# Attention over a graph's edges: kept rows times exponents on ScalarE, chunk by chunk, in place of VectorE

**Trace summary.** How to read it: one execution, slowest core, us unless ns; L and a number is a source line. 1 busy time by engine, 2 the same in 40 slices (tenths; PEclk the granted TensorE clock), 3 DMA queues, 4 the chain that set the end, 5 groups by cost and what they waited for, 6 DMA issues and landing times. The chain is left out here.

```text
span 7138.0 us, 161715 instructions
## 1 busy us (share of the span) xinstructions
PE 5757.1 (81%) x53590; PEld 4911.3 (69%) x53590; DVE 4489.7 (63%) x14253; ACT 2859.8 (40%) x7313; POOL 4557.5 (64%) x5026
## 2 busy tenths in 40 slices
PE   5888888888836666666666669999879999999995
PEld 5777777777736666666666647665568888888885
DVE  6555555555555555555555599887666666666666
ACT  4777777777623333333333336666410000000000
POOL 5777777777657777777777613221167666666773
PEclk8999999999957777676666679999889999999997
DMA  2222222222221111111111100000021111111111
GB/s 62 60 59 59 60 57 60 59 57 58 48 43 26 26 26 26 26 26 26 26 26 26 23 1 1 1 0 1 0 47 42 39 41 41 40 40 41 41 39 28
DMA packets 313540, 250.99 MB, mean 35 GB/s; under 512 B 181215, under 2 KB 207920, under 8 KB 313136
## 3 DMA queue, kind: packets, MB, share of 16 engines
q0 software_dynamic: 135168, 139.49, 11.8%
q1 hardware_dynamic: 178292, 110.49, 5.8%
HBM read 244.77 MB, written 4.86 MB: 35 GB/s over the span
## 5 line engine op out<-in xcount | busy, mean ns | idle before, releaser
L504 POOL DMA_INDIRECT xg<-table,idx x2848 | 2864.5, 1006 | 1153.1 <-issue 912.6
L623 PE MATMUL wide<-split,match 128*128 128x192 bf16 x14112 | 1999.6, 252 | 261.9 <-DVE xg L636 261.9
L504 POOL DMA_INDIRECT xg<-in_x,idx x1376 | 1441.1, 1047 | 433.5 <-issue 399.0
L623 PEld LDWEIGHTS wide<-split,match 128*128 128x128 bf16 x14112 | 1264.2, 100 | 528.4 <-issue 501.4
L623 PE MATMUL bank<-split,match 128*128 128x192 bf16 x9408 | 1582.7, 251 | 0.0
L604 DVE TENSOR_SCALAR match<-tile_key 128x512 bf16<-128x512 bf16 (+1 forms) x4716 | 1277.6, 337 | 25.8 <-PE bank L623 13.3
L1037 PE MATMUL bank<-hot,msg 128*65 128x80 f32 x3136 | 469.7, 343 | 648.6 <-DVE msg L1161 648.6
L1037 PEld LDWEIGHTS bank<-hot,msg 128*65 128x65 f32 x3136 | 423.2, 229 | 678.0 <-DVE msg L1161 678.0
L623 PEld LDWEIGHTS bank<-split,match 128*128 128x128 bf16 x9408 | 872.0, 100 | 4.1
L1535 ACT ACTIVATE msg<-msg 128x512 f32<-128x512 f32 x196 | 123.4, 630 | 1732.7 <-DVE msg L1575 1732.7
L1334 ACT CAST counts<-bank 128x400 bf16<-128x400 f32 (+3 forms) x784 | 595.2, 763 | 386.6 <-PE bank L1289 385.4
(11 more groups left out here) (267 smaller groups left out, 8852.1 us busy)
## 6 DMA issues: line engine op xcount, KB each, us to landing
attr<-in_edge_attr SPq DMA_DIRECT2D x196, 256.0 KB
xg<-table,idx POOLq DMA_INDIRECT x2848
xg<-in_x,idx POOLq DMA_INDIRECT x1376
src_b<-in_src_looked_up SPq DMA_DIRECT2D x49, 384.0 KB
src_b<-in_src_looked_up SPq DMA_DIRECT2D x49, 256.0 KB
attr<-in_edge_attr SPq DMA_DIRECT2D x196, 64.0 KB
idx<-in_src SPq DMA_DIRECT2D x588, 4.0 KB
si_all<-si_row SPq DMA_DIRECT2D x1, 3136.0 KB, 11.9
```

The lines of the kernel that those rows point to most:

```text
L504: nc.gpsimd.indirect_dma_start(xg[:, r, c, 0:D + (layer == 1)], None, table[layer][:, :], bass.IndirectOffsetOnAxis(ap=idx[:, r, c:c + 1], ...
L623: last = nc.tensor.matmul(self.at[c], self.match[:, j % 2, t - PIECES[j][0], c * P:(c + 1) * P], self.split[:, t].rearrange("p k d -> p (k ...
```

**Timings so far.**

| what | value |
|---|---|
| time, median of 3 (lowest to highest) | 7138.31 us (7137.24 to 7139.45) |
| the profiled execution's own time | 7139.8 us |
| its span in the profile | 7138.0 us |
| attention layer, 600 us from 3000 us on: GpSimd busy | 460.17 us |
| the same stretch: TensorE matmul busy, granted clock | 413.54 us, 0.69 |
| the same stretch: VectorE busy | 324.92 us |
| the same stretch: ScalarE busy | 222.24 us |

**Task.**

```python
s_i = x @ w_i
s_j = x @ w_j
e = jax.nn.leaky_relu(s_i[ei] + s_j[ej], LEAKY_SLOPE)
emax = jax.ops.segment_max(e, ei, num_segments=n)
ex = jnp.exp(e - emax[ei])
denom = jax.ops.segment_sum(ex, ei, num_segments=n)
alpha = ex / denom[ei]
out = jax.ops.segment_sum(alpha[:, None] * x[ej], ei, num_segments=n)
return jax.nn.relu(out)
```

**Patch.** Per group of edges, VectorE no longer copies the exponents to the message's 65th column and no longer multiplies the kept rows with the exponents. ScalarE does both: one copy of 8 elements, then eight activations of 64 elements, each scaled by one column of the exponents. They stand between the second exponential and the masks in ScalarE's program. VectorE keeps the rescaling of the sums.

```diff
                     @block.scalar
                     def _(act):
-                        def exps(n):
+                        def exps(n, r):
+                            q = r % 2
                             act.wait_ge(S["factor_in"], n + 1)
                             need(act, S["scaled"], n)
                             nc.scalar.activation(fac[:, :], drop[:, :], ACT.Exp).then_inc(S["factor_done"], 1)
                             act.wait_ge(S["exp_in"], n + 1)
                             need(act, S["msg_done"], n)
                             nc.scalar.activation(ex[:, :], ec[:, :], ACT.Exp).then_inc(S["exp_done"], 1)
+                            act.wait_ge(S["exp_done"], n + 1)
+                            need(act, S["scattered"], n - 1)
+                            nc.scalar.copy(msg[:, q, :, D], ex[:, :])
+                            for c in range(C):
+                                last = nc.scalar.activation(msg[:, q, c, 0:D], kept[:, r, c, 0:D], ACT.Copy, scale=ex[:, c:c + 1])
+                            last.then_inc(S["msg_done"], 1)
...
                             if reached(n, 2):
-                                exps(n - 2)
+                                exps(n - 2, (r - 2) % RING)
...
                     @block.vector
...
-                        def messages(n, r, at):
+                        def rescale(n, at):
 
                             dve.wait_ge(S["factor_done"], n + 1)
                             need(dve, S["added"], n)
                             nc.vector.tensor_tensor(node_sum[0:D + 1, at], node_sum[0:D + 1, at], fac[:, :],
                                                     ALU.mult).then_inc(S["scaled"], 1)
-                            dve.wait_ge(S["exp_done"], n + 1)
-                            need(dve, S["scattered"], n - 1)
-                            nc.vector.tensor_copy(msg[:, r % 2, :, D], ex[:, :])
-                            nc.vector.tensor_tensor(msg[:, r % 2, :, 0:D], kept[:, r, :, 0:D], ex[:, :].unsqueeze(2).to_broadcast([P, C, D]),
-                                                    ALU.mult).then_inc(S["msg_done"], 1)
```

More of the change, by code:

```diff
@@ L1105, in tail @@
                         def tail():
-                            exps(G - 2)
-                            exps(G - 1)
+                            exps(G - 2, (G - 2) % RING)
+                            exps(G - 1, (G - 1) % RING)
                         over_groups(act, step, tail)
@@ L1193, in step @@
                                 exponents(n - 2, (r - 2) % RING)
-                                messages(n - 2, (r - 2) % RING, windows.of(r, 2))
+                                rescale(n - 2, windows.of(r, 2))
                         def tail():
@@ L1200, in tail @@
                             exponents(G - 2, (G - 2) % RING)
-                            messages(G - 2, (G - 2) % RING, windows.of(0, 2))
+                            rescale(G - 2, windows.of(0, 2))
                             add(G - 2, windows.of(1, 3))
@@ L1204, in tail @@
                             exponents(G - 1, (G - 1) % RING)
-                            messages(G - 1, (G - 1) % RING, windows.of(1, 2))
+                            rescale(G - 1, windows.of(1, 2))
                             add(G - 1, windows.of(2, 3))
```

**Effect.** Change in run time: -0.45%.

The change made the kernel faster, by half of what was forecast. The five runs after have a median of 7103.37 us (7098.77 to 7108.78); five runs of the kernel before, on the same chips, have 7137.24 us (7130.89 to 7139.45). The ratio is 0.9955, with a 95% interval of 0.9940 to 0.9969: 34 us less, the interval 22 to 43 us. The forecast was 7070 us, 68 us less. The two profiled executions differ by 7138.0 - 7097.0 = 41.0 us of span, and the attention layer holds nearly all of it: from the first copy of kept rows to the last exponent of the edges it takes 4105.03 - 2053.97 = 2051.1 us before and 4061.92 - 2051.15 = 2010.8 us after.

What follows compares the result with a forecast made beforehand. GpSimd's gathers bound the attention layer at about 10.45 us a group; freed to 10.0, with the loop at about 10.05, it expected 10.1, saving about 0.35 us x 196, near 68 us: 7070 us, range 7040 to 7150 us.

Steps and rivals of the forecast that it cites:

- gathers no longer held up by VectorE's multiplication: GpSimd in the attention layer: one gather per group stretched, 1.57 against 0.95 us; freeing it gives about 0.45 us a group.
- the loop through ScalarE's message: Exponent, message, scatter, turn of the keys, look-up, next exponent's argument: averages 8.7 us before, about 10.05 us after.
- the floor: Time if nothing else binds once the gathers are freed: 89 us saved over 196 groups, 7049 us.
- the sum for that loop: Average loop of 8.7 us plus about 1.35 us for ScalarE's longer message: about 10.05 us, just the gathers' new pitch.
- the two terms that it did count: The average loop before, 8.7 us, and the later start of the masks on ScalarE, about 1.35 us more.
- a slower kernel: Case where most steps run like the one shown: 10.75 against 10.45 us, 59 us more, 7197 us; slower 0.15.
- the group that it read this from: Group in the timeline before: ScalarE's exponent at 3511.00 to its next argument's end on VectorE at 3520.41, 9.4 us.
- ScalarE's price: Message on ScalarE, a copy and eight scaled chunks: 2.1 us, by the eight masks, instead of 0.9 us.

**Why the prediction was right in its direction and twice too large.**

**Main cause of the gain: gathers no longer held up by VectorE's multiplication.** That was forecast, and it held. Before, eight gathers a group kept GpSimd busy without rest, and one of the eight was stretched: between 3000 and 3600 us 56 gathers, those that met VectorE's copy or multiplication as they began, took 1.41 us, all others 0.94 us. With the multiplication on ScalarE the mean gather fell from 1002 to 946 ns, 0.45 us a group, and the attention layer went from 10.46 to 10.24 us a group. With a spare multiplication of the same size on VectorE, both operands in SBUF, the mean gather rose again to 975 ns; with one operand read from PSUM it stayed at 945 ns. The Trainium skill, SBUF — State Buffer, § Who interferes with whom, says that a VectorE instruction with two inputs in SBUF contends with a GpSimd instruction that reads SBUF, and that one with at most one such input, outside VectorE's two-port modes, does not; the trace agrees (975 against 945 ns). The Trainium skill, SBUF — State Buffer, § Summary: rules for kernel authors, has the second of the two to issue wait until the first is done; a gather did wait, but a multiplication that began 0.09 us into a gather took 0.69 us, no longer than any other, and the measurement decides.

**A shorter program of VectorE was not the reason.** The spare multiplication from PSUM gave VectorE its 0.69 us a group back, and the kernel took 7100.57 us, no more than the 7103.37 us of the change alone.

**What halved the gain: the loop through ScalarE's message became the bound.** The prediction named this loop, from an exponent by way of message, scatter, transposes and look-up to the next exponent, and put it at 8.7 us before and 10.05 us after, level with the gathers' 10.0 us. It came to 10.24 us, while the gathers ran ahead at 10.00 us for eight until 3500 us. That the loop binds is shown by leaving out four of the eight chunks: the kernel took 7053.83 us, with the gathers back to back at 10.00 us a group, close to the 7049 us that the prediction had as the floor.

**The step that failed** is the sum for that loop, which added the longer message to an average of TensorE's work and held that work fixed. The terms, measured: the loop before 8.64 us (forecast 8.7), the message 2.41 - 1.18 = 1.23 us more (forecast 1.35). These alone give 9.87 us, and the gathers would have bound. The missing 0.36 us is TensorE's, a term that the sum put at nothing: its two sets of transposes went from 2.80 to 3.16 us, because the granted clock was 0.50, the lower level, through all of the first set and most of the second (0.59 to 0.60 on average) in every group between 2600 and 3900 us. Before, it drifted: the clock in the second set was anything between 0.50 and 1.00, and a group's two sets took anything between 2.0 and 3.4 us. That the forecast of the loop was short by no more than 0.2 us is partly luck: the two terms that it did count were too large by 0.18 us together.

**Nor is the new loop a sum of fixed durations.** With seven, eight and nine chunks on ScalarE the kernel took 7102.95, 7103.37 and 7105.05 us, each at 10.24 us a group: where the message is 0.24 us shorter or longer, the transposes are 0.22 us longer or 0.24 us shorter, by running more or less of them at the lower clock. With four chunks the loop no longer binds, the transposes drift as before (2.0 to 3.4 us, mean 2.80 us) and the gathers set the pace. So a message of seven chunks gains nothing over one of eight, and one of four gains 50 us.

**In numbers:** the forecast was 10.1 us a group and 7070 us, with 0.35 x 196 = 68 us saved. Measured were 10.24 us and 7103.37 us. From (10.46 - 10.24) x 196 one would expect 43 us; the attention layer of the two profiled executions took 40 us less, since the last two groups were shorter than the others before (8.33 and 9.73 us) and longer after (11.18 and 11.09 us). The medians differ by 34 us (interval 22 to 43 us). The prediction also priced a slower kernel, with a loop of 10.75 us in most groups; the group that it read this from was one of the slow ones of the drift, with 3.4 us of transposes, and no run had such a loop.

**ScalarE's price was read closely.** The prediction priced the message's eight chunks by ScalarE's eight multiplications of the masks, 2.1 us; they took 2.01 us, a start every 0.24 us. The Trainium skill, ScalarE: Activation LUTs, § What ACT_TABLE_LOAD costs, has 186 ns + 0.833 ns an element, about 93 ns more for an operand by pointer and as much overlap back to back, an estimate of 0.24 us for 64 elements; the trace agrees.

**What stays open:** why the loop settles at 10.24 us and not elsewhere. One attempt to move the clock, a product of 1.06 us on TensorE at the start of the gap before the scatter, left the granted clock at 0.67 and the kernel at 7100.47 us.

**What to carry to other kernels.**

When a change frees the engine that binds, look for the next closed loop and add it up at both levels of TensorE's clock, not at the mean: here the loop drifted through both while it had slack, and settled near the slow one when it bound. Look at which instruction is running when a DMA issue on GpSimd begins; here a VectorE multiplication with two SBUF inputs cost 0.45 us a group there, although VectorE itself had time to spare. Where a second loop is within some per cent of the first, taking a little off it may show nothing at all until it is short enough to let go.

**What the runs showed of the hardware that was not expected.**

- A gather on GpSimd was held up if a VectorE instruction with two SBUF inputs was running when it began, and then it ended 0.81 to 0.83 us after that instruction's end, where that was later than its own 0.94 us. Beside the multiplication that made 1.41 us (before) and 1.19 us (spare multiplication) against 0.94 us. VectorE paid nothing visible: 0.68 us before, 0.69 us as spare work, with SBUF or PSUM.
- The period of a loop that binds did not follow its parts: 2.17, 2.41 or 2.65 us between exponent and scatter, and 10.24 us each time.
- A float32 product of 128 x 512 put at the start of TensorE's idle time, with 1.9 us of idle behind it, did not raise the granted clock of what followed: 0.67 over 2400 to 3600 us with and without it.
